# The denominator's floor in the first stage, moved from VectorE's maximum to ScalarE's relu and sum

## The diff under test

ScalarE now reads the denominator from the bank as relu(den - 1e-8) and writes it to `den`; the logarithm adds 1e-8 by its bias, and an Identity adds 1e-8 to `den` in place, for GpSimd's product. VectorE's maximum (`guard`) is gone. Two constant columns, -1e-8 and 1e-8, are set by GpSimd at the start, so the counts of `pool_consts` grow by two.

```diff
@@ the scalar engine's unit
-                act.wait_ge(S["den_ready"], u + 1)
+
+                act.wait_ge(S["den_sum"], u + 1)
                 if u >= NQ:
                     act.wait_ge(S["newton"], u - NQ + 1)
                     act.wait_ge(S["quotient"], u - NQ + 1)
-                nc.scalar.activation(rec[q][:, :], den[q][:, :], ACT.Ln).then_inc(S["ln_done"], 1)
+                nc.scalar.activation(den[q][:, :], ps_den[u % 2][:, :], ACT.Relu,
+                                     bias=least[:, 0:1]).then_inc(S["den_ready"], 1)
+                act.wait_ge(S["den_ready"], u + 1)
+                nc.scalar.activation(rec[q][:, :], den[q][:, :], ACT.Ln, bias=least[:, 1:2]).then_inc(S["ln_done"], 1)
                 act.wait_ge(S["ln_done"], u + 1)
+                nc.scalar.activation(den[q][:, :], den[q][:, :], ACT.Identity,
+                                     bias=least[:, 1:2]).then_inc(S["den_full"], 1)
                 nc.scalar.activation(rec[q][:, :], rec[q][:, :], ACT.Exp, scale=-1.0).then_inc(S["recip_done"], 1)
@@ gpsimd, refine(u)
+                pool.wait_ge(S["den_full"], u + 1)
                 pool.wait_ge(S["recip_done"], u + 1)
@@ the vector engine
-            def guard(u):
-
-                dve.wait_ge(S["den_sum"], u + 1)
-                if u >= NQ:
-                    dve.wait_ge(S["newton"], u - NQ + 1)
-                V.tensor_scalar(den[u % NQ][:, :], ps_den[u % 2][:, :], DEN_MIN, None,
-                                ALU.max).then_inc(S["den_ready"], 1)
...
                 if u >= 1:
                     finish(u - 1)
-                guard(u)
@@ constants_pool
-    pool.wait_ge(pool_consts, 2)
+    nc.gpsimd.memset(v["least"][:, 0:1], -DEN_MIN).then_inc(pool_consts, 1)
+    nc.gpsimd.memset(v["least"][:, 1:2], DEN_MIN).then_inc(pool_consts, 1)
+    pool.wait_ge(pool_consts, 4)
```

More of the change, by code:

```diff
@@ L70, in build @@
         osc2 = sb("osc2", [P, B])
+        least = sb("least", [P, 2])
         packed = sb("packed", [P, 7 * WJ], U8)
@@ L106, in build @@
         names = """k_low fwd_scans back_started back_scans one_added weighed x_lo0 x_lo1 x_lo2 x_lo3 x1_out2 x1_out3 k_ahead k_in0 k_in1 x_in0 x_in1 x_in2 x_in3 xb_in0 xb_in1 x1_out0 x1_out1 x1_back cur_ready k_capped ek_ready ekv_ready
-            e_ready e_capped t0_ready den_scans den_part num_scans num_half den_sum num_sum den_ready lifted num_full ln_done
+            e_ready e_capped t0_ready den_scans den_part num_scans num_half den_sum num_sum den_ready den_full lifted num_full ln_done
             recip_done newton quotient ratio_done base0_ready logits_done l0_chain top_done exps_done picked picked_hi
@@ L186, in block_first @@
         v[n] for n in "x k x1_dram rw rb ebh ebl ident u_in ps_dec osc2 base1 xh xl".split())
-    ps_a, k_first, x_first = (v[n] for n in "ps_a k_first x_first".split())
+    ps_a, k_first, x_first, least = (v[n] for n in "ps_a k_first x_first least".split())
     ps_den, ps_num, ps_mix = [v["ps_g"], v["ps_u"]], v["ps_d"][0:2], v["ps_d"][2:4]
@@ L330, in _ @@
             constants_act(nc, v, act)
+            act.wait_ge(v["pool_consts"], 5)
             ek_of(0, 0)
@@ L351, in _ @@
                     nc.scalar.activation(ebh[:, :], eb[:, :], ACT.Copy).then_inc(v["eb_hi"], 1)
-                    act.wait_ge(v["pool_consts"], 3)
+                    act.wait_ge(v["pool_consts"], 5)
                     nc.scalar.activation(v["ones_r"][:, :], v["ones"][0:E, :], ACT.Copy).then_inc(v["eb_hi"], 1)
@@ L1522, in constants_pe @@
     pe.wait_ge(v["consts_in"], 48)
-    pe.wait_ge(v["pool_consts"], 3)
+    pe.wait_ge(v["pool_consts"], 5)
     nc.tensor.matmul(v["ps_a"][:, 0:B], v["ones"][:, :], v["cond_t"][:, :], start=True,
```

## The program it belongs to

```python
def _bi_wkv(r, k, v, w, u, time_emb):
    ...
    ek = jnp.exp(jnp.minimum(kf, 30.0))
    ekv = ek * vf
    ...                       # forward and backward scans of ekv and ek: nf, df, nb, db
    euk = jnp.exp(jnp.minimum(u.astype(jnp.float32)[None, None, :] + kf, 30.0))
    num = nf + nb - ekv + euk * vf
    den = df + db - ek + euk
    base = jax.nn.sigmoid(r.astype(jnp.float32)) * (num / jnp.maximum(den, 1e-08))
    out = base * (0.8 + 0.2 * tf)
    return out.astype(r.dtype)
```

## Baseline

| what | value |
|---|---|
| median of 3 runs | 697.37 us (696.92 to 702.29) |
| the profiled execution | 698.49 us, span 696.7 us |
| busy over the span | PE 78%, DVE 78%, ACT 58%, POOL 37% |
| busy from 35 to 55 us | PE 17.76, DVE 19.74, ACT 6.95, POOL 16.26 of 20 us |
| busy from 95 to 115 us | PE 16.72, DVE 18.50, ACT 9.66, POOL 11.61 of 20 us |
| busy from 115 to 135 us | PE 15.49, DVE 19.76, ACT 13.29, POOL 10.85 of 20 us |
| first predicated copy of the second stage | starts at 152.25 us |
| a table load of ScalarE | 1.28 us |

### Its profile

One profiled execution on the slowest core, in us unless ns is written; L12 is line 12 of the kernel. 1 busy time (PEld: TensorE's weight loads), 2 busy tenths in 40 slices (PEclk: granted clock), 3 DMA queues, 4 the chain that ended last, 5 costly groups with the idle time before them and its releaser, 6 DMA issues.

```text
span 696.7 us, 6126 instructions
## 1 busy us (share of the span) xinstructions
PE 546.9 (78%) x1994; PEld 384.9 (55%) x1994; DVE 541.7 (78%) x635; ACT 401.3 (58%) x477; POOL 259.3 (37%) x189
## 2 busy tenths in 40 slices
PE   3889986851566666676489999875999996899998
PEld 1334333421445555454368778554778764688886
DVE  5999999979999999989768887587897977411113
ACT  5326325859998999769357775264777536111111
POOL 3785665640000000002266774455698462100000
PEclk9999999985688889888789999897999999899999
DMA  7000000010000000000302200214111020310001
GB/s 261 21 1 0 16 31 16 0 72 11 13 12 11 12 11 11 12 0 16 135 16 75 62 16 16 61 61 141 71 35 42 17 60 30 121 61 0 1 0 62
DMA packets 16384, 28.04 MB, mean 40 GB/s; under 512 B 2464, under 2 KB 4000, under 8 KB 16352
## 3 DMA queue, kind: packets, MB, share of 16 engines
q1 hardware_dynamic: 16352, 27.65, 12.1%
HBM read 19.25 MB, written 8.39 MB: 40 GB/s over the span
## 4 chain that ended last, share of the span: by engine, by line
PE 20%; DVE 19%; issue 17%; POOL 12%; ACT 8%; DMA 1%; DVEq 0%; POOLq 0%; ACTq 0%
DVE ring L1372 8%; PE ps_g L1148 7%; PE ps_u L1148 7%; PE ps_d L1179 6%; POOL packed L1082 3%; ACT ring L698 3%; DVE ring L1411 3%; ACT L896 2%; POOL km_rounds L1070 2%; DVE wl L1377 2%; POOL packed L1086 2%; POOL ek_rounds L1062 1%; DVE packed L679 1%; POOL packed L1078 1%; DMA xs_rounds<-in_x 1%
## 5 line engine op out<-in xcount | busy, mean ns | idle before, releaser
L698 ACT ACTIVATE ring<-packed,lut_in,lut_d 128x1536 f32<-128x1536 uint8 (+1 forms) x104 | 144.2, 1460 | 11.6 <-DVE ring L1372 11.5
L1148 PE MATMUL ps_g<-xh,wh 128*128 128x512 f32 x144 | 68.5, 476 | 89.8 <-DVE wl L1377 69.5
L1148 PEld LDWEIGHTS ps_g<-xh,wh 128*128 128x128 f32 x144 | 32.5, 226 | 103.2 <-DVE wl L1377 73.4
L1062 POOL TENSOR_SCALAR ek_rounds<-kb_rounds 128x512 f32<-128x512 f32 x16 | 27.1, 1692 | 167.2 <-DMA kb_rounds<-in_k 166.0
L1247 DVE TENSOR_TENSOR ps_u<-act_h,ps_u 128x512 f32<-128x512 f32 x35 | 24.2, 691 | 76.2 <-PE ps_u L1148 70.4
L1372 DVE COPY_PREDICATED ring<-packed,ring 128x3072 f32<-128x3072 uint8 (+1 forms) x26 | 80.6, 3106 | 0.8 <-PEq L220 0.8
L896 ACT ACT_TABLE_LOAD x54 | 69.3, 1283 | 1.0
L935 ACT ACTIVATE hh<-ps_u 128x512 fp32r<-128x512 f32 x35 | 20.9, 597 | 83.6 <-DVE ps_u L1247 83.6
L1148 PE MATMUL ps_g<-xh,wl 128*128 128x512 f32 x144 | 65.6, 456 | 0.0
L1148 PE MATMUL ps_g<-xl,wh 128*128 128x512 f32 x144 | 65.2, 453 | 0.0
L1148 PE MATMUL ps_u<-xh,wh 128*128 128x512 f32 x144 | 58.9, 409 | 0.5 <-DVE hl L1252 0.5
(11 more groups left out here) (233 smaller groups left out, 1342.5 us busy)
## 6 DMA issues: line engine op xcount, KB each, us to landing
kb_rounds<-in_k SPq DMA_DIRECT2D x16, 256.0 KB, 2.6
packed<-in_idx SPq DMA_DIRECT2D x11, 192.0 KB, 2.4
kb_first<-in_k SPq DMA_DIRECT2D x8, 256.0 KB, 5.5
xb_first<-in_x SPq DMA_DIRECT2D x8, 256.0 KB, 5.7
base_rounds<-in_x SPq DMA_DIRECT2D x8, 256.0 KB, 4.1
xs_rounds<-x_scratch SPq DMA_DIRECT2D x8, 256.0 KB, 3.0
y<-xs_rounds SPq DMA_DIRECT2D x8, 256.0 KB, 2.1
xs_rounds<-in_x SPq DMA_DIRECT2D x8, 256.0 KB, 3.0
```

Of the source, the lines that this page charges most:

```text
L698: return nc.scalar.activation(dst, bit0, ACT.Identity, bias=v["lut_in"][:, 2 * n:2 * n + 1], scale=v["lut_d"][:, n:n + 1])
L1062: G.tensor_scalar(ek[u % 2], kb[u % 2], KMAX, None, ALU.min).then_inc(S["k_capped"], 1)
L1148: ins = nc.tensor.matmul(out, w[at][:, a], m[:, c, :], start=c == 0 and n == 0, stop=c == CC - 1 and n == 2)
```

## A guess before measuring

The prediction took VectorE to bound the first stage, and the second as well. Its terms, 9.7 us for the maxima + 3 for waits - 1 at the stage's end, gave 11.7 us less: 685.7 us, range 681.5 to 691.5.

## Timing with the edit

Run time went down by 0.52%.

The kernel after takes 693.98 us (692.20 to 696.36, 20 runs), the one before 696.95 us in the same comparison (694.47 to 702.55, 20 runs). The ratio is 0.9948, with a 95% interval of 0.9932 to 0.9965: about 3.6 us less by the ratio, where 11.7 were forecast. The profiled execution has a span of 691.8 us against 696.7.

The account below looks back on a forecast made before the run.

Parts of the forecast that it names:

- the ring: First stage: GpSimd's product and cap, TensorE's last addition, four ScalarE operations and hand-overs close a loop of 6.8 us a unit.
- What the removal is worth: First stage, VectorE: 16 maxima gone at 0.60 us each, 9.7 us, plus about 3 us of waits for TensorE's sum.
- the maxima themselves: First stage, VectorE: taking away 16 maxima saves 0.60 us each, 9.7 us.
- the waits in front of them: First stage: VectorE waited 4.1 + 0.2 us for TensorE's sum before the maxima; about 3 us of it goes.
- What the addition costs: First stage, ScalarE: relu and Identity, about 0.63 us each, 16 times, 20 us, fit in 47.9 us of waiting.
- under the some 7 us that VectorE keeps: First stage: the 6.8 us loop is shorter than VectorE's remaining unit of some 7 us.
- The end of the stage: End of first stage: table leaves hold ScalarE back; the last unit's later reciprocal costs about 1 us.
- That the second stage passes the gain on: Second stage: bound by VectorE from its first instruction, so it begins and ends earlier by the same, give or take TensorE's clock.
- The rival of table loads: First stage: relu or Identity costs ScalarE two 1.28 us loads a unit, 24 us more, 721 us; slower by over 1%: 0.05.

## Review

### Why the forecast of 11.7 us less came out as 3.6

**The main cause.** The change moves the floor of the denominator from VectorE (16 maxima of 0.68 to 0.69 us) to two operations of ScalarE, and these lie in a ring from unit to unit: GpSimd's product of one unit (`dr`, 1.27 us), its cap of the next (`eu`, 1.49), TensorE's last addition of the denominator (1.12), relu (0.69), logarithm (0.72), Identity (0.72), exponential (0.61), and the product again. One turn is 6.91 us by the timeline. VectorE by itself needs only 5.84 us for a plain unit once the maximum is gone, so the ring, and not VectorE, sets the plain units from the fourth to the seventh, at 1.07 us a turn beyond what VectorE needs. The number that shows it: with GpSimd's cap put ahead of its product, which cuts the ring and removes no work, the changed kernel took 687.95 us (0.9883 of before) in place of 693.98 (0.9948), while the same exchange in the kernel before gave nothing (1.0005).

**What the removal is worth: right in size.** The forecast took 9.7 us for the maxima themselves and 3 for the waits in front of them, 12.7 in all, and 1 back at the end of the stage. With the maximum gone and nothing in its place (which leaves the floor out and spoils the quotients) the kernel took 685.01 us, 0.9831 of before, 11.8 us less by that ratio. Up to the start of the eighth unit it was ahead by 62.67 - 56.23 = 6.4 us, and from there to the second stage by 89.58 - 83.95 = 5.6 us.

**What the addition costs: wrong, and this is the step that failed.** The forecast saw the ring, and its length almost exactly: 6.8 us, measured 6.91 (its four ScalarE operations were put at 2.5 us and measured 0.69 + 0.72 + 0.72 + 0.61 = 2.74). It then set the ring "under the some 7 us that VectorE keeps" and so priced its wait at nothing, and that 7 was too high for the plain units. It does not say how it came by the 7. Its mean of 7.9 us a unit (16 units from 15 to 142 us), less the 12.7 us of the removal over 16 units, would give 7.1; but the first scans of the units run from 8.87 to 133.06 us, 8.3 us apart in the mean, and either mean holds the side work of the router units and of the later ones. Plain units are shorter. In the timeline of the kernel before they start 6.43 us apart, with 0.60 us of that from the start of the maximum to the next scan:

```profile
39.24 1.21 DVE L544 TENSOR_TENSOR_SCAN fd_first<-ps_b,ek_first 128x512 f32<-128x512 f32 x1
...
45.07 0.68 DVE L554 TENSOR_SCALAR den_first<-ps_g 128x512 f32<-128x512 f32 x1
45.67 1.22 DVE L544 TENSOR_TENSOR_SCAN fd_first<-ps_b,ek_first 128x512 f32<-128x512 f32 x1
```

So 5.83 us are left, under the ring; with the maximum gone and nothing in its place plain units measured 5.84. With VectorE's maximum kept and the two additions made all the same, the kernel took 702.77 us, 1.0097 of before or 6.8 us more, with units of 7.7 us; with only the Identity taken out of the changed kernel it took 689.64 us, with a ring turn of 6.25 us where GpSimd's own stream left room for it.

**Where in the stage.** In the profiled executions VectorE's fourth unit starts 4.65 us earlier than before (28.15 against 32.80; some 2 us of that lie in this execution of the kernel before, see what stays open). Then the lead shrinks: 4.2 us at the fifth, 3.85 at the sixth, 3.6 at the seventh, 0.7 at the eighth. The lead at the eighth is so small because the seventh holds the router. There ScalarE goes from the exponential straight through two table loads, four sigmoids and two exponentials to the router's own, without a gap, and its position is set by the ring: the exponential of the sixth unit started at 53.13 us before and at 52.91 after. So VectorE's lead ended in waits of 1.04 us for TensorE's logits and 1.28 for the router's exponentials:

```profile
DVE ps_d L566 <- issue: 3.4, 1, 3.4
DVE fn_first L553 <- POOL ekv_first L413: 1.3, 2, 1.0
DVE zinv_first L615 <- ACT exps_first L361: 1.3, 1, 1.3
DVE x1s L586 <- issue: 1.1, 1, 1.1
DVE logits_first L600 <- PE ps_a L528: 1.0, 1, 1.0
DVE ring L1372 <- PEq L221: 0.8, 1, 0.8
DVE base L264 <- ACT base_first L315: 0.7, 1, 0.7
DVE base L571 <- POOL dr_first L405: 0.7, 1, 0.7
DVE base_first L571 <- POOL dr_first L405: 0.7, 1, 0.7
DVE quo_first L571 <- POOL dr_first L405: 0.6, 1, 0.6
```

These are VectorE's longest waits in the kernel after, 15 to 150 us (in total, times, longest; the `ring` of L1372 is a buffer of the program). From the eighth unit on, VectorE carries the bit masks and the mixing too, its units take 6.8 us and more, and the ring is hidden: from the first scan of the eighth unit to that of the last are 70.39 us before, 64.74 after and 64.69 with the maximum gone and nothing added. In the profiles the changed kernel reaches the second stage 6.8 us later than the one with nothing added (147.00 against 140.18 us): 5.7 of them are there at the eighth unit (61.96 against 56.23), and the rest is the end of the stage.

**The end of the stage: right in size.** The forecast gave 1 us back for the later reciprocal of the last unit. From the last unit's first scan to the second stage the kernel before took 19.19 us, the one with the maximum gone and nothing added 19.26, the changed one 20.30. The additions stand behind three leaves of the table on ScalarE:

```profile
129.19 4.78 ACT L698 ACTIVATE ring<-packed,lut_in,lut_d 128x1536 f32<-128x1536 uint8 x3
...
133.87 0.67 ACT L376 ACTIVATE den_first<-ps_u,least 128x512 f32<-128x512 f32 x1
...
135.95 0.62 ACT L383 ACTIVATE rec_first<-rec_first 128x512 f32<-128x512 f32 x1
...
136.66 0.76 DVE L566 SCALAR_TENSOR_TENSOR ps_d<-ps_d,osc,rec_first 128x512 f32<-128x512 f32 x1 [3.45 <-issue]
```

The timeline of the kernel after: VectorE's quotient waits 3.45 us, until ScalarE's exponential of 135.95 has ended.

**That the second stage passes the gain on: right.** The forecast had the second stage begin and end earlier by the same. From its first predicated copy to the end are 544.4 us before, 544.8 after, and 542.7 to 544.3 in the five other kernels that were run.

**The rival of table loads: did not happen.** The forecast's way to a slower kernel was that relu or Identity makes ScalarE load a table and load back, twice 1.28 us a unit. In the kernel after, relu, logarithm, Identity and exponential start at 43.89, 44.61, 45.37 and 46.00 us with no load between, and ScalarE has nine table loads up to 200 us, as before. The Trainium skill, "ScalarE: Activation LUTs", section "Table sets: the hidden batching unit", says that cheap functions such as relu and identity are in every set; the trace agrees.

**What stays open.** The profiled execution of the kernel before had waits of 1.39 and 1.03 us for TensorE's sums in its first units, in a stretch from 15 to 35 us in which TensorE's mean granted clock was 0.91 of full. With GpSimd's two instructions exchanged, that kernel ran the stretch at 1.00, with one wait of 0.85 us, and reached the eighth unit at 60.32 in place of 62.67 us, yet its median time is the same. The profiles' difference of 4.9 us between before and after thus holds some us of that execution, and the ratios are the better measure. By the ratios the changed kernel is 8.1 us behind the one with nothing added. The exchange gives 4.5 back, and the end of the stage holds 1.0. The 2.6 us that are left were not traced, and are about as wide as the intervals of these runs.

### What to carry to other kernels

An engine's idle time says that it can take more work, not that the work is off the path. When an operation moves to an engine with room, follow its result around: if it comes back to the same engine or buffer one unit later, sum the ring, and compare it with the bound engine's shortest unit after the change, read as the distance of two starts in the timeline less what is removed, not with its mean. If the ring is longer, look first for the place in a stream where it closes only by order (here, a product ahead of a cap that does not need it), since turning two instructions round removes no work (it gave 4.5 us here, and nothing in the kernel before, where the ring was not the longer).

### What the runs showed of the hardware

A bias from a tile of constants went with a ScalarE operation of 128 x 512 that is some 93 ns longer: the logarithm took 723 ns with one and 630 without, the exponential without one 614 to 631.

VectorE's TENSOR_SCALAR from SBUF to SBUF can start beside a running GpSimd product of two tensors, but then ends only after it. In the traces of all the kernels, from 10 to 160 us, all but one that began so did this. First the kernel before, then two stretches of the kernel after:

```profile
57.89 0.18 DVE L605 TENSOR_SCALAR neg_max_first<-top_first 128x4 f32<-128x4 f32 x1
...
59.21 0.42 DVE L540 TENSOR_SCALAR ek_first<-kb_first 128x512 f32<-128x512 f32 x1
```

```profile
56.58 1.42 POOL L444 TENSOR_TENSOR ev_first<-eu_first,kb_first 128x512 f32<-128x512 f32 x1
...
56.79 1.49 DVE L549 TENSOR_SCALAR ek_first<-kb_first 128x512 f32<-128x512 f32 x1
...
121.60 1.27 POOL L444 TENSOR_TENSOR ev_first<-eu_first,kb_first 128x512 f32<-128x512 f32 x1
121.61 1.29 DVE L606 TENSOR_SCALAR neg_max_first<-top_first 128x4 f32<-128x4 f32 x1
```

VectorE's cap of 512 columns took 0.42 us alone and 1.49 us beside the product, and an operation on four columns took 0.18 us with a product about to end (56.76 to 58.04 us) and 1.29 us when both started together. It does not hold for every instruction: just behind, a MATCH_REPLACE8 took 0.20 us at 122.89, inside a product from 122.83 to 124.11. The Trainium skill, "GPSIMD Engine Reference", section "Specifications", has GpSimd's SBUF interfaces shared with VectorE, with contention for some kinds of VectorE instruction; the trace agrees for TENSOR_SCALAR. In the first router unit of the changed kernel this costs nothing, since VectorE waits for ScalarE's exponentials behind it anyway; in the second it costs about 1 us. There the kernel with nothing added has the same operation at 0.81 us, against 0.20 before, so of what tells the two apart it is at most 0.5 us.
